# First stage of a GNN kernel: groups of 512 edges, a triangular combination, and row gathers issued during zeroing

**Profiler page.** One profiled execution on the slowest core, in us unless ns is written; L12 is line 12 of the kernel. 1 busy time (PEld: TensorE's weight loads), 2 busy tenths in 40 slices (PEclk: granted clock), 3 DMA queues, 4 the chain that ended last, 5 costly groups with the idle time before them and its releaser, 6 DMA issues. The chain is left out here.

```text
span 5859.9 us, 89512 instructions
## 1 busy us (share of the span) xinstructions
PE 4257.9 (73%) x26732; PEld 3077.2 (53%) x26732; DVE 4077.3 (70%) x7028; ACT 3044.4 (52%) x5296; POOL 2511.9 (43%) x1483
## 2 busy tenths in 40 slices
PE   0266666688799999999999999977766444544443
PEld 0124444344467777777777777755555344444443
DVE  0264344699867777777777777766665578888877
ACT  0000000244356666666666666644443588888888
POOL 0007777200046666666666666668887100000000
PEclk9997777899999999999999999988898676666666
DMA  9705544799845555555555555545566599999997
GB/s 413 303 11 104 94 79 80 230 410 410 334 158 206 206 219 207 205 207 215 210 204 208 212 214 204 208 138 115 114 127 146 177 327 325 332 333 329 326 329 275
DMA packets 341962, 1309.89 MB, mean 224 GB/s; under 512 B 45705, under 2 KB 97668, under 8 KB 266828
## 3 DMA queue, kind: packets, MB, share of 16 engines
q1 hardware_dynamic: 211166, 973.80, 46.0%
q0 software_dynamic: 84672, 128.51, 12.1%
q10 hardware_dynamic: 46078, 207.03, 8.6%
HBM read 821.77 MB, written 487.39 MB: 223 GB/s over the span
## 5 line engine op out<-in xcount | busy, mean ns | idle before, releaser
L829 DVE TENSOR_TENSOR tl<-tf,th 128x512 f16<-128x512 f32 (+1 forms) x784 | 1058.8, 1407 | 262.4 <-ACT th L782 262.4
L900 POOL TENSOR_TENSOR usum<-usum,ub 128x1024 f32<-128x1024 f32 x196 | 643.8, 3284 | 667.8 <-DVE ub L842 667.7
L742 PE MATMUL pc<-w2h,th 128*128 128x256 f16 x3136 | 854.8, 273 | 1.4 <-DVE ub L842 1.4
L744 PE MATMUL pc<-w2h,tl 128*128 128x256 f16 x3136 | 854.8, 273 | 0.0
L743 PE MATMUL pc<-w2l,th 128*128 128x256 f16 x3136 | 854.8, 273 | 0.0
L1276 PE MATMUL ut<-ident,un 128*128 128x128 f32 x1568 | 334.2, 385 | 592.9 <-DMA un<-ubuf 552.2
L779 ACT ACTIVATE tf<-pt,bias,scale 128x512 f32<-128x512 f32 (+1 forms) x784 | 611.5, 780 | 9.6 <-PE pt L732 9.6
L782 ACT ACTIVATE th<-pt,bias,scale 128x512 f16<-128x512 f32 (+1 forms) x784 | 616.4, 786 | 0.0
L794 ACT ACTIVATE sq<-ub 128x1024 f32<-128x1024 f32 x196 | 207.2, 1057 | 782.2 <-DVE ub L842 782.2
L1276 PEld LDWEIGHTS ut<-ident,un 128*128 128x128 f32 x1568 | 287.9, 207 | 617.0 <-issue 433.2
L903 POOL TENSOR_TENSOR qsum<-qsum,sq 128x1024 f32<-128x1024 f32 x196 | 548.3, 2798 | 0.0
(11 more groups left out here) (185 smaller groups left out, 9852.0 us busy)
## 6 DMA issues: line engine op xcount, KB each, us to landing
agg<-zrows SPq DMA_DIRECT2D x196, 1024.0 KB, 18.7
xb<-in_x SPq DMA_DIRECT2D x195, 512.0 KB, 9.5
ab<-agg SPq DMA_DIRECT2D x195, 512.0 KB, 8.8
xc<-in_x SPq DMA_DIRECT2D x195, 512.0 KB, 4.7
ac<-agg SPq DMA_DIRECT2D x195, 512.0 KB, 5.5
ubuf<-ub ACTq DMA_DIRECT2D x195, 512.0 KB, 4.7
un<-ubuf SPq DMA_DIRECT2D x97, 1024.0 KB, 11.6
xn<-in_x SPq DMA_DIRECT2D x97, 1024.0 KB, 6.6
```

The source lines that it names most:

```text
L742: nc.tensor.matmul(o, th[s][:, k, c], w2h[:, k, :], start=(k == 0), stop=False)
L744: last = nc.tensor.matmul(o, tl[s][:, k, c], w2h[:, k, :], start=False, stop=(k == KH - 1))
L829: nc.vector.tensor_tensor(tl[s][:, m, 0:n], tf[:, m, 0:n], th[s][:, m, 0:n], ALU.subtract).then_inc(tl_ready, 1)
L900: nc.gpsimd.tensor_tensor(usum[0:P], usum[0:P], ub[s][0:P], ALU.add).then_inc(usum_done, 1)
```

**Starting point.**

| | us |
|---|---|
| median of 3 runs | 5858.88 (5853.59 to 5861.79) |
| the profiled execution's own time | 5861.64 |
| its span | 5859.9 |
| first stage: last store of zeroes ends about | 252 |
| first stage: first gather, first add | about 424, 434.5 |
| first stage: start of the last add | 1079.44 |
| first block of the z sweep on VectorE | 1094.04 |

**Computes.**

```python
# layer 0: aggregate, two-layer MLP with batch norms, residual
agg = segment_sum(x[src], dst, num_segments=N)
z = (1.0 + eps_gin) * x + agg
t = relu(batchnorm(z @ W1 + b1, g1, bt1))
x1 = layernorm(x + relu(batchnorm(t @ W2 + b2 + x, g2, bt2)))
# layer 1: weighted messages along the turned edges
support = x1 @ LW.T
agg2 = segment_sum(edge_weight[:, None] * support[dst], src, num_segments=N)
out = layernorm(x1 + agg2)
```

**Patch.**

- A group holds 512 edges instead of 256: 49 groups, 4 gathers and 4 adds each. All edges lie in columns of 195 or 196 per partition, so that the loads of the lists span 128 partitions; they are issued on SyncE ahead of the zeroing, and gathers wait for src and dst alone.
- The pass that counted dst ahead of the groups is gone. One instruction (`scalar_tensor_tensor` with `accum_out`) compares the keys, masks the result to edges at or before the own one, and counts; an edge whose count is above 1 goes to a spare row. The matrix is triangular, so TensorE does 10 blocks of 16 for a group. The count for src moves to the second edge stage, where its matrix is made in the same way.
- GpSimd issues 112 gathers (28 groups) before the first add; the other 84 are spread between the adds. There are 24 buffers of sums instead of 4, and 4 of rows.
- 8 instead of 12 blocks of x are loaded ahead of the z sweep, in the last groups.
- Weight conversion moves behind the groups. The loops of the stage are written out.

```diff
-XRING = 12
+XPRE = 8
 ERING = 4
 EG = 8
 EBUF = 4
+KA = 4
+AROWS = 4
+ASUMS = 24
+ASEL = 2
...
-        s.C = -(-e // (128 * K)) * K
+        s.C = -(-e // (128 * KA)) * KA
         s.NG = s.C // K
+        s.NA = s.C // KA
...
-        full_p, rest = E // C, E % C
-
-        def load_edges(eng, to, ap):
-
-            eng.dma_start(to[0:full_p, :], ap[0:full_p * C].rearrange("(p c) -> p c", c=C)).then_inc(idx_loaded, 16)
-            n = 1
+        per, rest = E // 128, E % 128
+
+        def load_edges(eng, to, ap, done):
+
+            eng.dma_start(to[:, 0:per], ap[0:per * 128].rearrange("(p c) -> p c", c=per)).then_inc(done, 16)
             if rest:
-                eng.dma_start(to[full_p:full_p + 1, 0:rest],
-                              ap[full_p * C:E].rearrange("(a c) -> a c", a=1)).then_inc(idx_loaded, 16)
-                n = 2
-            return n
-
-        IDX_LOADS = 5 * (2 if rest else 1)
+                eng.dma_start(to[0:rest, per:per + 1],
+                              ap[per * 128:E].rearrange("(p c) -> p c", c=1)).then_inc(done, 16)
+
+        LOADS = 2 if rest else 1
 
         def group_columns(g):
             return bass.ds(g * K, K)
 
-        def spread_keys(g, keys, dg, done):
-
-            nc.vector.tensor_tensor(dg[:, :, :], ident[:, :].unsqueeze(1).to_broadcast([128, K, 128]),
-                                    keys[:, group_columns(g)].unsqueeze(2).to_broadcast([128, K, 128]),
-                                    ALU.mult).then_inc(done, 1)
-
-        def key_row(g, row, dg, done):
-
-            nc.tensor.matmul(row[:, 0:K * 128], ones[:, :], dg[:, :, :].rearrange("p k j -> p (k j)"),
-                             start=True, stop=True).then_inc(done, 1)
-
-        def select_chunk(g, k, keys, row, to):
-
-            return nc.vector.tensor_scalar(to[:, k, :], row[:, 0:K * 128], keys[:, bass.ds(g * K + k, 1)], None, ALU.is_equal)
+        def select_chunk(k, key, row, to, count):
+
+            return nc.vector.scalar_tensor_tensor(out=to[:, 0:(k + 1) * 128], in0=row[:, 0:(k + 1) * 128], scalar=key,
+                                                  in1=upto[k][:, :], op0=ALU.is_equal, op1=ALU.mult, accum_out=count)
 
         with ph, nc.Block() as block:
             @block.sync
             def _(sp):
+                sp.wait_ge(idx_cleared, 5)
+                load_edges(sp, gsrc, src, idx_loaded)
+                load_edges(sp, key_i[:, 0, :], dst, idx_loaded)
+                load_edges(sp, key_i[:, 1, :], src, idx2_loaded)
+                load_edges(sp, gdst, dst, idx2_loaded)
+                load_edges(sp, wgt, ew, idx2_loaded)
                 sp.wait_ge(consts_made, 1)
 
                 def zero(z, slot, use):
@@ -235,8 +229,8 @@
 
                 over(sp, 0, sh.NZ, RING, zero)
                 sp.wait_ge(table_zeroed, 16 * sh.NZ)
-                for s in range(XRING):
-                    sp.wait_ge(sums_ready, min(3 * s + 1, NG))
+                for s in range(XPRE):
+                    sp.wait_ge(sums_ready, NA - 2 * XPRE + 2 * s)
...
-                act.wait_ge(idx_cleared, 5)
-                load_edges(act, gsrc, src)
-                load_edges(act, gdst, dst)
-                load_edges(act, key_i[:, 0, :], dst)
-                load_edges(act, key_i[:, 1, :], src)
-                load_edges(act, wgt, ew)
-
-                def evacuate(g, slot, use):
+
+                for g in range(NA):
                     act.wait_ge(comb_ready, g + 1)
-                    after(act, sums_added, (g - ERING + 1) * (16 * K))
-                    nc.scalar.copy(sums[slot][:, :, :], comb[:, :].rearrange("p (k d) -> p k d", k=K)).then_inc(sums_ready, 1)
-
-                over(act, 0, NG, ERING, evacuate)
+                    after(act, sums_added, (g - ASUMS + 1) * (16 * KA))
+                    nc.scalar.copy(sums[g % ASUMS][:, :, :],
+                                   comb[g % 2][:, :].rearrange("p (k d) -> p k d", k=KA)).then_inc(sums_ready, 1)
 
             @block.gpsimd
             def _(pool):
                 nc.gpsimd.memset(ident[:, :], 0.0).then_inc(pool_consts, 1)
                 nc.gpsimd.memset(ones[:, :], 1.0)
-                nc.gpsimd.memset(before[:, :, :], 1.0).then_inc(pool_consts, 1)
+                for k in range(KA):
+                    made = nc.gpsimd.memset(upto[k][:, :], 1.0)
+                made.then_inc(pool_consts, 1)
                 pool.wait_ge(pool_consts, 2)
                 nc.gpsimd.affine_select(out=ident[:, :], in_=ident[:, :], compare_op=ALU.not_equal, fill=1.0,
                                         base=0, pattern=[[-1, 128]], channel_multiplier=1)
-                for k in range(K):
-                    nc.gpsimd.affine_select(out=before[:, k, :], in_=before[:, k, :], compare_op=ALU.is_gt, fill=0.0,
-                                            base=128 * k, pattern=[[-1, K * 128]], channel_multiplier=1)
-                nc.gpsimd.iota(spare_i[:, :], pattern=[[128, K]], base=N + 1, channel_multiplier=1).then_inc(pool_consts, 1)
-                pool.wait_ge(idx_loaded, 16 * IDX_LOADS)
-
-                def gather(g, slot, use):
-                    after(pool, comb_ready, g - ERING + 1)
-                    pool.wait_ge(rows_picked, g + 1)
+                for k in range(KA):
+                    own = upto[k][:, k * 128:(k + 1) * 128]
+                    nc.gpsimd.affine_select(out=own, in_=own, compare_op=ALU.is_ge, fill=0.0,
+                                            base=0, pattern=[[-1, 128]], channel_multiplier=1)
+                nc.gpsimd.iota(spare_i[:, :], pattern=[[128, KA]], base=N + 1, channel_multiplier=1).then_inc(pool_consts, 1)
+                pool.wait_ge(idx_loaded, 16 * 2 * LOADS)
+
+                def gather(c):
+                    g, k = c // KA, c % KA
+                    after(pool, comb_ready, g - AROWS + 1)
                     pool.sem_inc(pool_passed, 1)
-                    for k in range(K):
-                        pool.indirect_dma_start(rows_x[slot][:, k, :], None, x,
-                                                IOA(ap=picked[slot][:, k:k + 1], axis=0)).then_inc(x_gathered[slot], 16)
-
-                def add(g, slot, use):
+                    pool.indirect_dma_start(rows_x[g % AROWS][:, k, :], None, x,
+                                            IOA(ap=gsrc[:, c:c + 1], axis=0)).then_inc(x_gathered[g % AROWS], 16)
+
+                def add(g):
                     pool.wait_ge(sums_ready, g + 1)
+                    pool.wait_ge(cnt_ready, g + 1)
                     pool.wait_ge(table_zeroed, 16 * sh.NZ)
-                    after(pool, sums_added, g * (16 * K))
+                    after(pool, sums_added, g * (16 * KA))
                     pool.sem_inc(pool_passed, 1)
-                    for k in range(K):
-                        pool.indirect_dma_start(agg, IOA(ap=target[slot][:, k:k + 1], axis=0), sums[slot][:, k, :], None,
+                    for k in range(KA):
+                        c = g * KA + k
+                        pool.indirect_dma_start(agg, IOA(ap=tdst[:, c:c + 1], axis=0), sums[g % ASUMS][:, k, :], None,
                                                 compute_op=ALU.add).then_inc(sums_added, 16)
 
-                def both(g, slot, use):
-                    gather(g + 2, *back(slot, use, -2))
-                    add(g, slot, use)
-
-                for g in range(2):
-                    gather(g, g, 0)
-                over(pool, 0, NG - 2, ERING, both)
-                for g in range(NG - 2, NG):
-                    add(g, g % ERING, g // ERING)
-                pool.wait_ge(sums_added, NG * 16 * K)
+                early = (ASUMS + AROWS) * KA
+                for c in range(early):
+                    gather(c)
+                c = early
+                for g in range(NA):
+                    add(g)
+                    upto_now = early + -(-(g + 1) * (C - early) // (NA - AROWS))
+                    while c < min(upto_now, C):
+                        gather(c)
+                        c += 1
+                pool.wait_ge(sums_added, NA * 16 * KA)
...
+                def aims(k, keys, diff, base):
+
+                    dve.wait_ge(dve_c, k)
+                    nc.vector.tensor_tensor(diff[:, :].rearrange("p (g k) -> p g k", k=KA),
+                                            spare[:, :].unsqueeze(1).to_broadcast([128, NA, KA]),
+                                            keys[:, :].rearrange("p (g k) -> p g k", k=KA), ALU.subtract).then_inc(dve_c, 1)
+                    dve.wait_ge(dve_c, k + 1)
+                    nc.vector.tensor_tensor(base[:, :], keys[:, :], diff[:, :], ALU.subtract).then_inc(dve_c, 1)
+
+                def spread_keys(g):
+                    nc.vector.tensor_tensor(diag[:, :, :], ident[:, :].unsqueeze(1).to_broadcast([128, KA, 128]),
+                                            kdst[:, g * KA:(g + 1) * KA].unsqueeze(2).to_broadcast([128, KA, 128]),
```

(215 more changed lines are left out.)

31 lines of the change are left out of this document (13 added, 18 removed).

**Effect.** Change in run time: -4.6%.

The changed kernel takes 5587.42 us (median of 4 runs, 5580.31 to 5594.32) against 5860.34 us of the kernel before (5853.59 to 5864.49 beside it): a ratio of 0.9535, with a 95% interval of 0.9519 to 0.9552, or 272.9 us less. The span of the profiled execution is 5582.5 us.

The account below looks back on a forecast made before the run. GpSimd was taken to set the pace in the first stage's groups. 5859 us, less 279 for the first stage, plus 5 for fewer x blocks, 5 for the second edge stage and 10 for slower gathers, gave 5600 us, range 5560 to 5690.

Parts of the forecast that it names:

- GpSimd sets the pace among the groups: First stage, groups: GpSimd busy for 508.68 of 654 us, TensorE at 422 and VectorE at 260 us below it.
- an earlier first add: First stage: zeroing, lengthened by early gathers, ends at 290 us and adds start then instead of at 434, 144 us earlier.
- shorter groups: First stage, adds: 49 groups of 512 edges at 10.5 us make 515 us, 135 us less.
- the term of the count pass: First stage: the separate count of dst, from about 252 to 430 us behind the zeroing, comes off the path.
- the wait behind a group's adds: Groups of 512: four adds take 7.1 us, their landing 3.2 us with two gathers fitting in; 10.3 to 10.5 us.
- The end of the zeroing: First stage: about 252 us before, lengthened by some 35 us by 112 gathers, so put at 290 us.
- the 35 of the sum: Zeroing: 112 early gathers move 14.7 MB, which at 423 GB/s lengthens it by some 35 us.
- gathers slowed beside the zeroing: First stage: an allowance of 10 us added for early gathers that are slower beside the zeroing.
- Four blocks of x fewer: Loads ahead of the z sweep: 2.1 MB less at 423 GB/s, 5 us given back.
- The second edge stage: Same gathers and adds on GpSimd, added small VectorE work should hide: 0 to 15 us, entered as 5 us.
- their term: First stage, adds: 49 groups at 10.5 us, 515 us in all.
- The strongest way to a slower kernel: First stage: gathers crawl, first add after 400 us, wait grows to 16 us, kernel at 5880 us; slower given 0.03.

**Why the prediction was right, and which of its steps was wrong.**

The prediction gave 5600 us (5560 to 5690), and the kernel takes 5587 us instead of 5860. It said that GpSimd sets the pace among the groups, and that the first stage would end 279 us earlier: 144 us by an earlier first add (290 instead of 434 us) and 135 us by shorter groups. The two terms came out at 133.9 and 136.0 us.

**The main cause, with the number that shows it.** The first stage ends 271 us earlier. The larger part of that, 174 us, comes from the count of dst no longer standing behind the zeroing, and the loading of the edge lists alone is enough for it. In the kernel before, the issue of the last list began at 173 us and took until 212 us, and VectorE waited until 236 us for the lists, so that the count pass could not start until the zeroing was nearly over. With the kernel before and only the lists' loads changed (layout over 128 partitions, ahead of the zeroing), the count pass still in place, the kernel took 5691 us, 172 below the kernel before; the first add moved from 434.5 to 260.9 us, and the z sweep behind the first stage from 1096.5 to 922.0 us. With the layout alone it took 5675 us, with the place alone 5700 us: either part takes away the late landing, which needed both, the old layout and the zeroing beside the loads. The other 97 us come from groups of 512 together with gathers ahead of the adds.

**The step that failed: the term of the count pass.** The prediction put the early start down to the separate count (zeroing, count and groups "one after the other"), whose 178 us behind the zeroing the change was to take away. The order was right for that trace, the reason was not. VectorE's waits in the kernel before showed it, with the start of its first instruction behind the wait and of GpSimd's first gather behind the pass:

```profile
DVE spare L332 <- DMA wgt<-in_edge_weight: 191.2, 1, 191.2
...
236.26 0.17 DVE L332 CAST spare<-spare_i 128x2 f32<-128x2 int32 x1 [191.17 <-DMA wgt<-in_edge_weight]
...
423.81 1.15 POOL L286 DMA_INDIRECT rows_x<-in_x,picked  x1 [420.85 <-DVE picked L373]
```

and the same wait in the kernel with only the layout changed:

```profile
DVE spare L329 <- DMA wgt<-in_edge_weight: 16.3, 1, 16.3
```

So the pass takes 187 us, from 236.8 to 423.8 us. It depends on the lists alone and not on the table, and once the lists are there it runs under the zeroing: with lists loaded early it took the same 187 us and ended at 205 us, some 55 us before the first add found the table ready. Taking the pass away on top of that gave nothing that was seen: the new code with groups of 256 and few early gathers, which has no such pass and combines with a triangular matrix, began its z sweep at 929.0 us, and the old code with early lists and the pass at 922.0 us. The number came out right because both ways take the count out of the stretch behind the zeroing.

What the runs do not show is the opposite case, the pass taken away and the lists as late as before. In the changed kernel 19.2 us pass from the first gather (12.7 us) to the end of the first copy of sums (31.9 us). Behind lists that are there at 236.3 us that would be 255.5 us, an estimate, and with early lists the first add came at 260.9 us. So the removal alone may well have brought the same 174 us. It is shown that early lists suffice, and not that they were needed.

The Trainium skill, page "DMA: Bandwidth & Descriptors", section "Why a DMA increments its semaphore by 16 and not by 1", says that a DMA from SyncE's or ScalarE's queue is spread over the largest number of engines up to 16 that divides the slowest dimension of both its sides, so that 128 partitions go to 16 engines and 127 to one. The times of the runs are in keeping with that rule: the issue that follows a load of 127 partitions took 36 to 39 us beside the zeroing for four of the five lists, and 4 to 6 us ahead of it for the last four; with 128 partitions no issue took more than 3.6 us. No view here shows single DMA engines, so that the spreading itself was not seen, and the shape of the rest (one row or one column) changed together with the 127 partitions.

**The step that held: the wait behind a group's adds.** The prediction had 10.3 to 10.5 us for a group of 512, made of four adds and a landing of 3.2 us into which two gathers fit, 515 us in all; it was 508.9 us. The changed kernel and three variants of it show that the two changes act on one wait and do not simply add up:

| first zz block at, us | few early gathers (16) | 112 early gathers |
|---|---|---|
| groups of 256 | 929.0 | 957.8 |
| groups of 512 | 893.1 | 825.1 |

The lines behind the table are those of that block on VectorE (shortest, median and longest in ns, first and last start in us) in four kernels. Groups of 256 with few early gathers:

```profile
L471 DVE TENSOR_TENSOR zz<-zb,zz x196: 1208/1218/1220, 929.0 to 1423.6; 128x1024 f16<-128x1024 f32 x195, 40x1024 f16<-40x1024 f32 x1
```

Groups of 256 with 112:

```profile
L471 DVE TENSOR_TENSOR zz<-zb,zz x196: 1209/1218/1221, 957.8 to 1452.5; 128x1024 f16<-128x1024 f32 x195, 40x1024 f16<-40x1024 f32 x1
```

Groups of 512 with few:

```profile
L471 DVE TENSOR_TENSOR zz<-zb,zz x196: 1211/1218/1220, 893.1 to 1387.6; 128x1024 f16<-128x1024 f32 x195, 40x1024 f16<-40x1024 f32 x1
```

The changed kernel:

```profile
L471 DVE TENSOR_TENSOR zz<-zb,zz x196: 1209/1218/1221, 825.1 to 1321.2; 128x1024 f16<-128x1024 f32 x195, 40x1024 f16<-40x1024 f32 x1
```

At 256 edges the two gathers of a group (2.6 us) fit into the wait (3.2 us). Moving them ahead leaves the wait empty (GpSimd idle for 1.87 us in a group) and lengthens the zeroing: 28.8 us lost. At 512 edges there is one wait for four gathers, and two of them are paid: a group takes 12.7 us with all four behind its adds and 10.4 us with two. Moving gathers ahead gives 68.0 us there. The larger group alone gives 35.9 us, both together 103.9 us.

**The small terms.** The end of the zeroing was put at 290 us; the first add starts at 300.6 us. The zeroing now starts behind the lists, at 11.4 instead of 3.1 us, and the early gathers lengthen it by 0.36 us each, 40 us for 112 against the 35 of the sum: 252 + 8.3 + 40 us make 300. The prediction had no term for the later start. It added 10 us for gathers slowed beside the zeroing, but GpSimd was not slowed: it issued the 112 from 12.7 to 157.5 us, 1.29 us each. So that term covers the 10.6 us by luck, for another cause. Four blocks of x fewer were to cost 5 us; the z sweep grew by 1.6 us and the stretch ahead of it shrank by 1.5. The second edge stage was given 5 us and took 0.4 us more. All that lies behind the last add came out 7.5 us shorter, and the adds 6 us shorter than their term, so that the total lies 13 us below the forecast.

**The other side.** The strongest way to a slower kernel was that gathers would crawl beside the zeroing and hold up the first add. They did land later beside the zeroing, after 7.5 us in the median instead of 2.8, but the four buffers of rows cover that (GpSimd waited 7.3 us in all for TensorE to free one), and the last of the 112 was issued 143 us before the table was ready. The wait behind a group's four adds stayed at 3.15 us.

**What to carry to other kernels.**

Before a pass is taken away, look at what its first instruction waited for: here a late load had pushed a pass of 187 us out of a stretch in which it would have cost nothing, and laying the same lists over 128 partitions instead of 127 and a rest brought two thirds of the gain. When work is moved off an engine's path, ask whether it stood in a wait that remains; then the move gives nothing until the waits become fewer (here one for four adds instead of one for two), and the two changes have to be tried together as well as apart. Read single runs by the stage that was changed: an unchanged sweep of 1280 us that varies by 28 us hides a difference of 29.

**What the runs showed of the hardware.**

- Loads of 97 KB over 127 partitions, issued on ScalarE's queue beside 1 MB stores that filled the DMA engines (423 GB/s), held that queue for 36 to 40 us each; the same loads on SyncE's queue ahead of the stores for 4.7 us in the mean. Over 128 partitions and beside the stores, no issue of a list took more than 3.6 us. The shape of the rest of each list changed with the layout.
- From the end of a group's last add on GpSimd to the start of the next add that waits for its landing pass 3.1 to 3.3 us, whether no, one or two gathers are issued in between. The Trainium skill, page "DMA: Bandwidth & Descriptors", section "Anatomy of one DMA — SWDGE (gpsimd) path", puts about 2.0 us of fixed cost on each DMA of GpSimd's path, most of it the receipt of the last write. By 2.0 us and 128 KB at its 436 GB/s that would be an estimated 2.3 us; the trace has 3.8 us from issue to landing for an add and 2.8 us for a gather without zeroing beside it, and the measurement decides.
- Gathers beside the zeroing landed after 7.5 us in the median, and 96 of them lengthened it by 34.4 us, 0.36 us each, which is 128 KB at about 366 GB/s.
- TensorE's granted clock was 0.82 from 100 to 200 us and 0.50 (1.2 of 2.4 GHz) from 200 to 260 us, and TensorE had nothing to do from 161 us on (a wait of 150.28 us that ended at 311.37 us). It stood at 0.64 to 0.68 among the groups (320 to 800 us), where TensorE was busy for 30 to 44% of the time. From 320 us on no wait of GpSimd, which set the pace there, was for TensorE or for the sums that ScalarE copies (4.5 us in all were for VectorE).
